# Graph layers on one core: the first 16 tiles gathered from raw x, constants loaded as a table

### What is the reference?

```python
h = jnp.maximum(_layernorm(x, axis=-1), 0.0)
ew = (edge_weight - edge_weight.min()) / (edge_weight.max() - edge_weight.min() + 1e-08)
# one layer, for h = h0 and then for its result
xj = x[src]
for r in range(4):
    mask = (edge_type == r).astype(x.dtype)[:, None]
    m = m + mask * (xj @ W[r])
out = segment_sum(m * ew[:, None], dst) + x @ root + bias
# the end: relu after the first layer only
x = x + layer2(relu(layer1(h)))
```

### What does the change do?

The first lap's 16 tiles are gathered from raw `x` into the buffer of `h_rows[1]`, each once the source indices are loaded, and layer-normalised there (moments on VectorE, relu with scale and bias on ScalarE). Their selects are built by VectorE in one operation each. The constants come as one table from HBM instead of POOL's iotas, memsets and selects. The two all-reduces on POOL become TensorE transposes and matmuls. ScalarE normalises all 25 row blocks, x is loaded from a second, blocked copy, the clearing of `sums` is spread over POOL, VectorE, ScalarE and a DMA, and loads are reordered over the queues. The diff is cut.

```diff
+TAIL = N_EDGES // P
+RAW_GROUPS = SLOTS
+FIRST_SPLITS = {2: (0,), 3: (1,), 4: (2,), 5: (3, 4)}
...
+        raw_rows_sb = h_rows[1]
+        ones = sb("ones", [P, P])
...
         CLEAR_BY_POOL = NODES * R // 4
-        CLEAR_BY_ACT = NODES * R * 5 // 8
+        CLEAR_BY_DVE = CLEAR_BY_POOL + 3800
+        CLEAR_BY_ACT = CLEAR_BY_DVE + 2600
         LAST_NODES = N_NODES - LAST * P
-        BY_ACT = (3, 3, 3, 3, 4)
...
         @block.sync
         def _(sp):
-            for c in range(CHUNKS):
-                sp.dma_start(x_sb[:, chunk_cols(c)].rearrange("p (b f) -> p b f", f=F), chunk_of(x_rows, c)
-            sp.dma_start(dst_sb[:, :], dst).then_inc(edges_loaded, 16)
-            sp.dma_start(base_sb[:, :], window_base.partition_broadcast(P)).then_inc(edges_loaded, 16)
-            sp.dma_start(type_sb[:, :], edge_type).then_inc(edges_loaded, 16)
             sp.dma_start(src_sb[:, :], src).then_inc(src_loaded, 16)
             for c in range(CHUNKS):
+                sp.dma_start(x_sb[:, chunk_cols(c)], x_blocks[:, chunk_cols(c)]).then_inc(x_loaded[c], 16)
+            sp.dma_start(constants_sb[:, 0:FIRST_CONSTANTS], constants[:, 0:FIRST_CONSTANTS]).then_inc(constants_loaded, 16)
+            sp.wait_ge(sums_by_pool, 1)
+            sp.dma_start(sums[:, CLEAR_BY_ACT:], sums[:, 0:NODES * R - CLEAR_BY_ACT]).then_inc(sums_by_dma, 16)
+            for l, (w, root, b) in enumerate(((W1, root1, b1), (W2, root2, b2))):
+                sp.dma_start(W_sb[l][:, :], w).then_inc(params_loaded, 16)
+                sp.dma_start(root_sb[l][:, :], root).then_inc(params_loaded, 16)
+                sp.dma_start(b_sb[l][:, :], b).then_inc(params_loaded, 16)
+            sp.dma_start(constants_sb[:, FIRST_CONSTANTS:], constants[:, FIRST_CONSTANTS:]).then_inc(last_constants_loaded, 16)
+            for c in range(CHUNKS):
 
                 sp.wait_ge(rows_by_act, c + 1)
-                sp.wait_ge(rows_by_pool, c + 1)
                 sp.dma_start(chunk_of(rows[0], c), h_rows[0][:, chunk_cols(c)].rearrange("p (b f) -> p b f", f=F)
                              ).then_inc(rows_stored, 16)
...
         @block.gpsimd
         def _(pool):
             nc.gpsimd.memset(eps[:, :], 1e-5).then_inc(eps_ready, 1)
-            nc.gpsimd.iota(numbers[:, :], pattern=[[1, BCOLS]], base=0, channel_multiplier=0,
-                           allow_small_or_imprecise_dtypes=True).then_inc(constants_ready, 1)
-
...
-            nc.gpsimd.iota(node_id[:, :], pattern=[[P, BLOCKS]], base=0, channel_multiplier=1,
-            nc.gpsimd.memset(ones[:, :], 1.0).then_inc(identity_ready, 1)
-            nc.gpsimd.memset(identity[:, :], 0.0).then_inc(identity_ready, 1)
...
-            nc.gpsimd.memset(zeros[:, :], 0.0).then_inc(zeros_ready, 1)
-            nc.gpsimd.memset(sums[:, 0:CLEAR_BY_POOL], 0.0).then_inc(sums_cleared, 1)
-            for c in range(CHUNKS):
-
-                pool.wait_ge(norm_ready, c + 1)
-                mine = range(c * PER_CHUNK + BY_ACT[c], (c + 1) * PER_CHUNK)
-                for b in mine:
-                    shifted = nc.gpsimd.tensor_scalar(h_rows[0][:, b * F:(b + 1) * F], x_sb[:, b * F:(b + 1) * F],
-                                                      rstd[:, b:b + 1], shift[:, b:b + 1], ALU.mult, ALU.add)
-                shifted.then_inc(rows_shifted, 1)
-                pool.wait_ge(rows_shifted, c + 1)
-                share = h_rows[0][:, mine[0] * F:(mine[-1] + 1) * F]
-                nc.gpsimd.tensor_scalar(share, share, 0.0, None, ALU.max).then_inc(rows_by_pool, 1)
-
-            pool.wait_ge(extremes_ready, 1)
-            nc.gpsimd.partition_all_reduce(extremes_all[:, :], extremes[:, :], P,
-                                           bass.bass_isa.ReduceOp.max).then_inc(extremes_reduced, 1)
+            nc.gpsimd.memset(ones[:, :], 1.0).then_inc(ones_ready, 1)
+            nc.gpsimd.memset(sums[:, 0:CLEAR_BY_POOL], 0.0).then_inc(sums_by_pool, 1)
+            pool.wait_ge(src_loaded, 16)
+            for g in range(RAW_GROUPS):
+                for k in range(GROUP):
+                    t = g * GROUP + k
+                    nc.gpsimd.indirect_dma_start(
+                        out=raw_tile(t), out_offset=None, in_=x_rows,
+                        in_offset=bass.IndirectOffsetOnAxis(ap=src_sb[:, t:t + 1], axis=0)).then_inc(raw_gathered[g], 16)
...
             def gather(l, g, s, lap):
 
 
-                pool.wait_ge(slot_indexed[l], g + 1)
+                pool.wait_ge(slot_indexed[l], g + 1 - raw_groups(l))
                 pool.sem_inc(gathers_begun, 1)
                 for k in range(GROUP - by_matmul(l, lap, s)):
...
-                for lap in range(MATMUL_FROM[l]):
+                for lap in range(raw_groups(l) // SLOTS, MATMUL_FROM[l]):
                     for s in range(SLOTS):
                         gather(l, lap * SLOTS + s, s, lap)
                 with pool.Fori(MATMUL_FROM[l], LAPS) as lap:
                     for s in range(SLOTS):
                         gather(l, lap * SLOTS + s, s, lap)
-                if l == 0:
-
-                    pool.wait_ge(irregular_ready, 1)
-                    nc.gpsimd.partition_all_reduce(irregular_all[:, :], irregular[:, :], P,
-                                                   bass.bass_isa.ReduceOp.max).then_inc(irregular_reduced, 1)
...
-            act.wait_ge(eps_ready, 1)
-            for c in range(CHUNKS):
+            act.dma_start(dst_sb[:, :], dst).then_inc(edges_loaded, 16)
+            act.dma_start(base_sb[:, :], window_base.partition_broadcast(P)).then_inc(edges_loaded, 16)
+            act.dma_start(type_sb[:, :], edge_type).then_inc(edges_loaded, 16)
...
+            def chunk_std(c):
                 blocks = slice(c * PER_CHUNK, (c + 1) * PER_CHUNK)
                 act.wait_ge(moments_ready, c + 1)
                 nc.scalar.activation(rstd[:, blocks], moments[:, blocks, 1], ACT.Sqrt, bias=eps[:, :]
                                      ).then_inc(std_ready, 1)
 
+            def chunk_rows(c):
                 act.wait_ge(norm_ready, c + 1)
-                for b in range(c * PER_CHUNK, c * PER_CHUNK + BY_ACT[c]):
+                for b in range(c * PER_CHUNK, (c + 1) * PER_CHUNK):
                     last = nc.scalar.activation(h_rows[0][:, b * F:(b + 1) * F], x_sb[:, b * F:(b + 1) * F], ACT.Relu,
                                                 bias=shift[:, b:b + 1], scale=rstd[:, b:b + 1])
                 last.then_inc(rows_by_act, 1)
+
+            def raw_std(g):
+                tiles = slice(g * GROUP, (g + 1) * GROUP)
+                act.wait_ge(raw_moments_ready, g + 1)
+                nc.scalar.activation(raw_rstd[:, tiles], raw_moments[:, tiles, 1], ACT.Sqrt, bias=eps[:, :]
+                                     ).then_inc(raw_std_ready, 1)
+
+            def raw_rows(g):
+
+                act.wait_ge(raw_norm_ready, g + 1)
+                for k in range(GROUP):
+                    t = g * GROUP + k
+                    last = nc.scalar.activation(raw_tile(t), raw_tile(t), ACT.Relu,
+                                                bias=raw_shift[:, t:t + 1], scale=raw_rstd[:, t:t + 1])
+                last.then_inc(raw_normed, 1)
...
@@ -420,6 +434,9 @@
 
                 act.wait_ge(windows_summed[l], g - SLOTS + 1)
                 place_index(l, g, s)
+                renew_select(l, g, s)
+
+            def renew_select(l, g, s):
                 build_select(l, g, s, range(LAST_TILES if is_static(g) and g == GROUPS - 1 else GROUP))
...
+            act.wait_ge(eps_ready, 1)
+
+            nc.scalar.activation(rstd[:, 0:1], eps[:, :], ACT.Sqrt, bias=eps[:, :]).then_inc(std_set, 1)
+            nc.scalar.memzero(sums[:, CLEAR_BY_DVE:CLEAR_BY_ACT]).then_inc(sums_cleared, 1)
+            act.wait_ge(std_set, 1)
             act.wait_ge(src_loaded, 16)
             for s in range(SLOTS):
-                place_index(0, s, s)
-            nc.scalar.memzero(sums[:, CLEAR_BY_POOL:CLEAR_BY_ACT]).then_inc(sums_cleared, 1)
-            for l, (w, root, b) in enumerate(((W1, root1, b1), (W2, root2, b2))):
-                act.dma_start(W_sb[l][:, :], w).then_inc(params_loaded, 16)
-                act.dma_start(root_sb[l][:, :], root).then_inc(params_loaded, 16)
-                act.dma_start(b_sb[l][:, :], b).then_inc(params_loaded, 16)
+                place_index(0, RAW_GROUPS + s, s)
+            chunk_std(0)
+            for c in range(CHUNKS):
+                if c + 1 < CHUNKS:
+                    chunk_std(c + 1)
+                chunk_rows(c)
+            raw_std(0)
+            for g in range(RAW_GROUPS):
+                if g + 1 < RAW_GROUPS:
+                    raw_std(g + 1)
+                raw_rows(g)
+            act.wait_ge(rows_by_act, CHUNKS)
             act.wait_ge(weights_ready, 1)
-            for s in range(SLOTS):
-                build_select(0, s, s, range(GROUP))
-
-            act.wait_ge(rows_by_pool, CHUNKS)
-            act.wait_ge(rows_by_act, CHUNKS)
```

(224 more changed lines are left out.)

5 lines of the change are left out of this document (removed).

### Where does the old version spend its time?

One profiled execution on the slowest core, in us unless ns is written; L12 is line 12 of the kernel. 1 busy time (PEld: TensorE's weight loads), 2 busy tenths in 40 slices (PEclk: granted clock), 3 DMA queues, 4 the chain that ended last, 5 costly groups with the idle time before them and its releaser, 6 DMA issues.

```text
span 865.0 us, 21391 instructions
## 1 busy us (share of the span) xinstructions
PE 793.3 (92%) x5940; PEld 762.6 (88%) x5940; DVE 654.0 (76%) x938; ACT 597.0 (69%) x1929; POOL 624.5 (72%) x678
## 2 busy tenths in 40 slices
PE   0138999999999999999988999999999999999998
PEld 0137999999999999999988899999999999999997
DVE  5227788788788788778838878878878878877882
ACT  5575677777777777777648677677767767767762
POOL 5577777777777777777736777777777777777773
PEclk9999999999999999999998999999999999999999
DMA  6222222222222222222221222222222222222221
GB/s 174 77 52 68 68 68 70 83 68 67 83 68 67 77 74 67 69 81 68 67 77 47 53 56 61 55 56 58 58 55 59 59 56 58 58 55 59 59 56 43
DMA packets 39005, 57.50 MB, mean 66 GB/s; under 512 B 11764, under 2 KB 25312, under 8 KB 38944
## 3 DMA queue, kind: packets, MB, share of 16 engines
q0 software_dynamic: 20608, 42.25, 18.7%
q1 hardware_dynamic: 17612, 13.48, 4.8%
q10 hardware_dynamic: 724, 0.86, 0.4%
HBM read 45.40 MB, written 4.84 MB: 58 GB/s over the span
## 4 chain that ended last, share of the span: by engine, by line
PE 82%; DVE 7%; issue 4%; POOL 4%; DVEq 1%; DMA 1%; ACT 0%; ACTq 0%; POOLq 0%; SPq 0%
PE gather_ps L793 31%; PE window_ps L766 17%; PE edge_ps L793 13%; PE block_ps L848 10%; DVE source_onehot L599 6%; PE other_block_ps L808 5%; PE block_ps L828 2%; PE block_ps L826 2%; POOL gathered L329 2%; DMA gathered<-rows,slot_index 1%; POOL h_rows L317 1%; PE other_block_ps L848 0%; POOL h_rows L322 0%; PE turned_ps L848 0%; DVE gathered L610 0%
## 5 line engine op out<-in xcount | busy, mean ns | idle before, releaser
L329 POOL DMA_INDIRECT gathered<-rows,slot_index x644 | 609.9, 947 | 213.9 <-issue 198.4
L599 DVE TENSOR_TENSOR source_onehot<-other_block_ps,node_id 128x1664 fp32r<-128x1664 f32 (+1 forms) x276 | 497.7, 1818 | 29.8 <-PE other_block_ps L808 24.3
L414 ACT ACTIVATE select<-select,weight,minus_weight 128x96 f32<-128x96 f32 x782 | 301.7, 456 | 39.1 <-ACT select L407 36.7
L793 PE MATMUL gather_ps<-parts,source_onehot 128*128 128x256 f32 x2300 | 309.6, 289 | 0.1
L793 PEld LDWEIGHTS gather_ps<-parts,source_onehot 128*128 128x128 f32 x2300 | 284.5, 190 | 0.3 <-DVE source_onehot L599 0.3
L766 PE MATMUL window_ps<-select,gathered 128*128 128x96 f32 x1564 | 207.8, 277 | 56.4 <-DMA gathered<-rows,slot_index 51.7
L766 PEld LDWEIGHTS window_ps<-select,gathered 128*128 128x128 f32 x1564 | 196.7, 197 | 58.8 <-issue 58.6
L407 ACT ACTIVATE select<-numbers,key 128x96 f32<-128x96 f32 x782 | 229.3, 364 | 9.4 <-DVE minus_weight L543 9.4
L580 DVE TENSOR_TENSOR sums<-sums,window_ps 128x96 f32 x392 | 98.6, 252 | 117.3 <-PE window_ps L766 86.2
L793 PE MATMUL edge_ps<-parts,source_onehot 128*128 128x256 f32 x1150 | 162.3, 293 | 4.6 <-DVE source_onehot L599 2.2
L793 PEld LDWEIGHTS edge_ps<-parts,source_onehot 128*128 128x128 f32 x1150 | 145.4, 193 | 13.6 <-DVE source_onehot L599 12.6
(11 more groups left out here) (79 smaller groups left out, 160.8 us busy)
## 6 DMA issues: line engine op xcount, KB each, us to landing
gathered<-rows,slot_index POOLq DMA_INDIRECT x644, 2.5
sums<-zeros SPq DMA_DIRECT2D x24, 256.0 KB, 2.8
x_sb<-x_rows SPq DMA_DIRECT2D x5, 320.0 KB, 5.1
rows<-h_rows SPq DMA_DIRECT2D x5, 320.0 KB, 2.9
rows<-h_rows SPq DMA_DIRECT2D x24, 64.0 KB
out_rows<-h_rows SPq DMA_DIRECT2D x24, 64.0 KB
W_sb<-W ACTq DMA_DIRECT2D x2, 256.0 KB
ew_sb<-edge_weight ACTq DMA_DIRECT2D x1, 196.0 KB, 2.8
```

The costliest lines, as they stand in the source:

```text
L329: nc.gpsimd.indirect_dma_start(out=gathered[:, s, k, :], out_offset=None, in_=rows[l], in_offset=bass.IndirectOffsetOnAxis(ap=slot_index[: ...
L414: last = nc.scalar.activation(select[:, s, k, :], select[:, s, k, :], ACT.Relu, bias=weight[:, ds(g * GROUP + k, 1)], scale=minus_weight[: ...
L599: nc.vector.tensor_tensor(source_onehot[:, blocks, :], sources_ps[:, None, k * P:(k + 1) * P].to_broadcast([P, count, P]), node_id[:, bloc ...
L793: last = nc.tensor.matmul(gather_ps[q // len(HALVES)][:, 0:PARTS * F], source_onehot[:, b, :], parts[l][:, b, :, :].rearrange("p q f -> p ...
```

### How long did it take before?

| what | before |
|---|---|
| time, median of 3 runs (range) | 868.55 us (867.64 to 870.13) |
| profiled execution: its time; span in the trace | 866.76 us; 865.0 us |
| TensorE busy in the span | 793.3 us (92%) |
| POOL busy | 624.5 us (72%) |
| ScalarE busy | 597.0 us (69%) |
| VectorE busy | 654.0 us (76%) |
| DMA issues: x chunk, 320 KB, issue to landing | 5.1 us |
| indirect gather, issue to landing | 2.5 us |

### What happened to the run time?

Run time went down by 1.7%.

The changed kernel takes 853.72 us (median of 4 runs, 852.26 to 856.60) against 868.10 us (median of 4, 866.43 to 870.13) for the kernel before: 14.4 us less, ratio 0.9833, 95% interval 0.9801 to 0.9865. The forecast was 847.5 us: the time lies in its range of 841 to 856 us, the gain is two thirds of the 21 us that it expected.

The account below looks back on a forecast made before the run. TensorE bounds the kernel after 70.8 us, a POOL chain its start; the first piece moves from 70.8 to 49.5 us, saving 21 us: 868.6 - 21 = 847.5 us, range 841 to 856, faster 0.94.

Parts of the forecast that it names:

- TensorE bounds the rest, and only the start can pay: After 70.8 us TensorE is busy 364.7 of 369.2 us, second layer alike; gain only from an earlier first piece.
- Gathers: POOL at the start: sixteen raw gathers end near 26 us, lap 1's follow at once and end near 47 instead of 72.
- ScalarE's chain: Start: last raw group lands about 28.5 us, normalising 3 us, cast 2.84 us, 16 selects 11 us, ending about 46.
- the last term, source columns to first piece: End of the start chain: source columns, spread and one one-hot take 3 to 4 us; first piece near 49.5 us.
- The way to the other side: Start: loads, sums copies, stores, raw gathers collide; raw gathers take twice as long (+21 us); near 869 us; slower 0.04.
- POOL's early idle: POOL at the start: 6.1 us of issue idle ahead of the all-reduce at 29.52 us.

### Why was the forecast right in direction and a third of its gain did not come?

**The main cause is that POOL's first 16 gathers no longer wait for the stored rows.** Before, all gathers stood behind them, from 30.09 us on, and the first piece of matmul gathering on TensorE could not start until 70.79 us. With 16 tiles gathered from raw x they run from 4.33 us on, and the first piece starts at 53.38 us. With lap 0 gathered from the stored rows and everything else of the change kept, the first gather waited 20.86 us for the rows, the first piece came at 64.54 us and the kernel took 863.5 us instead of 853.7. So about 10 of the 14.4 us are the raw gathers; the rest of the change, with iotas, all-reduces and its share of the rows gone from POOL, is worth 3.9 us.

Of the 21 us that were forecast, 3.9 are missing because the first piece came at 53.38 us and not near 49.5, and about 2.5 because the second layer became slower. The two make up nearly all of the 6.6 us.

**TensorE bounds the rest, and only the start can pay: right for the first layer, with a hole in the second.** In 369.2 us from the first piece on, TensorE is busy 365.2 us after and 364.7 us before, and the 17.4 us won at the start are still 17.2 us at the layer's end. That the second layer would take over the whole gain was wrong by about 2.5 us.

**Gathers: right in time, but the rows were late.** The raw gathers were to end near 26 us and ended at 24.2 us. ScalarE was to begin its 25 row blocks at 8.5 us and began at 11.03: VectorE now takes the second chunk's moments ahead of the first chunk's norm, and it waited for that chunk until 9.18 us, as an x chunk lands after 8.2 us instead of 5.1. The raw gathers are not the reason: with lap 0 gathered from the stored rows a chunk took 8.2 us as well and the row blocks began at 10.86 us. They did slow the stores, which landed after 6.4 us with them, 4.4 us without them and 2.9 us before; the first gather of stored rows started at 27.37 us with them and 24.55 us without. Lap 1's gathers therefore stood still for 3.14 us and ended at 47.7 us, close to the 47 of the forecast. It cost nothing here, since the last of them do not hold the first piece: with splits and columns moved it started at 46.44 us, before the last gather of lap 1.

**ScalarE's chain: right in its sum, partly by luck.** Raw rows, cast and 16 selects were forecast to end at 46 us; the columns followed them at 46.22 us. But the last raw tile landed at 26.9 us and not at 28.5, and normalising its group took 5.7 us and not 3: VectorE builds four selects (0.94 us) between the group's moments and its norm, and ScalarE's rows of the last two groups take 3.2 us. The two errors nearly cancel.

**The step that failed is the last term, source columns to first piece: 3 to 4 us were set for it, and it took 7.2 us.** The columns hold the source indices that TensorE spreads over the partitions; VectorE compares them with the node numbers to make one-hots. The term counted one one-hot. VectorE's order is two one-hots (3.56 us), an add and two splits of 1.55 us together, and TensorE waits for the last split. The trace of before had shown the same. Its chain of waits leaves the gathers with the 24th of the first 32, landed at 62.8 us, and reaches the first piece 8 us later through a window, the spread, the one-hots and a split; the 32nd gather started only at 70.33 us:

```profile
60.34 2.45 DMA gathered<-rows,slot_index
62.92 1.99 PE window_ps L766 x8
64.92 1.35 PE other_block_ps L808 x6
...
68.09 1.75 DVE source_onehot L599
70.00 0.75 DVE parts L618
70.79 3.16 PE edge_ps L793 x13
```

With the splits done one group earlier the step took 4.0 us, as forecast, the piece started at 50.56 us and the kernel took 850.6 us; with the columns placed ahead of the selects instead, the piece started at 49.16 us and the kernel took 849.1 us; with both at 46.44 us, and that kernel took 845.9 us, 21.5 us less than the one before. That this is the gain the forecast expected is chance: its first piece came 24.4 us earlier than before, not 21, and nearly 3 us of that do not show in the time.

**The second layer gave back 2.5 us, which no step foresaw.** Its stretch from the first to the last turned block went from 362.8 to 365.3 us, a lap from 16.52 to 16.63 us. The change left the work of its loop alone, but VectorE's program ahead of it grew by 60 instructions. Idle instructions alone moved the stretch: 40 of them in the kernel that takes lap 0 from the stored rows brought it from 362.5 to 365.1 us, 24 in the changed kernel from 365.3 to 362.1 us. In a slow lap VectorE's first add after the output block's matmuls starts later behind the window's matmuls than in a fast one, and TensorE then waits for a one-hot. The timelines of VectorE, before and after, in one lap, with the window's matmuls at 611.20 and 594.87 us:

```profile
612.53 0.25 DVE L580 TENSOR_TENSOR sums<-sums,window_ps 128x96 f32 x1 [0.88 <-PE window_ps L766]
```
```profile
596.32 0.25 DVE L608 TENSOR_TENSOR sums<-sums,window_ps 128x96 f32 x1 [0.98 <-PE window_ps L857]
```

It starts 1.33 us after the start of the matmuls before and 1.45 us after. So it is in nearly every lap: 1.33 or 1.34 us in the three kernels with a stretch of 362.1 to 362.8 us, 1.45 or 1.46 us in the five with 365.0 to 365.3 us. The waits of TensorE in the second layer of the kernel after (total us, times, longest) hold a line that the kernel before does not have:

```profile
PE other_block_ps L907 <- DVE source_onehot L627: 3.2, 20, 0.2
```

That the place decides is shown. Why a place is slow is not: fast ones were instructions 450, 470 and 534, the slow one 510 (counted with semaphore instructions and jumps: 511, 532 and 596, and 572). The Trainium skill, page "Runtime: NRT & Kernel Launch", section "Instruction fetch mechanics", says that an engine refills its instruction memory in blocks of 256 instructions and that a taken branch to a block that isn't at hand stalls. No run here shows that this is the delay, and the slow loop does not fetch more: from 490 to 820 us, 20 laps, instruction queue q8 moved 20 packets before and after alike, and q14 none before and one after.

**The way to the other side** (copies and raw gathers collide, each gather takes twice as long, POOL's early idle stays) came true in the landings alone: raw gathers landed after 5.8 us instead of the 2.5 of stored rows, but POOL issued them at the same 1.25 us each, and its first one started at 4.33 us.

### What carries over to other kernels?

When a first stage waits for a result to reach HBM, ask whether its first tiles can be fetched from the input and finished in SBUF; here that was worth about 10 us. Then follow the new chain to the very instruction that gates the bound engine, in the queue order of each engine: splits and columns that stood late in their engines' order held the first piece back by 7 us, and moving them took about 7 us off the time. A change of a few microseconds in a loop that was not touched can come from where the loop now stands in an engine's program, so compare the lap times of untouched stages before explaining the whole difference by the change.

### What did the runs show of the hardware that was not expected?

The same loop of VectorE ran at 362.1 to 362.8 us (three kernels) or at 365.0 to 365.3 us (five kernels) for the second layer's 23 turned blocks, by its place in the program: 0.7%. Gathers issued by POOL kept their pace of 1.25 us each while they landed after 5.8 us (from raw x, with some 320 to 420 GB/s moving in all) instead of 2.5 us (from the stored rows, some 50 GB/s). The other way round, the stores beside the raw gathers landed after 6.4 us, and after 4.4 us in the kernel without raw gathers.
